# One attention stage reordered: the next group's query projection issued behind attend, and GpSimd's scatters issued by half units

## The chip, the cores and the metric

The kernel runs on one core of a Trainium2 chip. The metric is the device time of one execution in microseconds, the median over runs.

## The reference

A batch of 32 sequences of 128 tokens with 128 features (float32) goes through four layers. Each layer adds a cross-attention of the layer-normed x on a context, and then a mixture of experts of the layer-normed x. Only the third layer's attention (L2) and the routing that follows it matter here:

```python
x = x + _L2_xattn_ref(_layernorm(x), ctx_1024, ctx_1024, mask, W_q, b_q, ...)   # 16 heads of 8
x = x + _L2_ffn_ref(_layernorm(x), centroid, Wg, bg, W1, b1, W2, b2)

# _L2_ffn_ref: for each token the 2 of 8 experts whose centroids are farthest
dist = jnp.sqrt(jnp.maximum(d2, 1e-12))
w, sel = jax.lax.top_k(dist, K)
...
for e in range(E):
    h = jax.nn.silu(xs @ Wg[e] + bg[e]) * (xs @ W1[e] + b1[e])
    out = out + we[:, e:e + 1] * (h @ W2[e] + b2[e])
```

## The kernel before, in words

Every engine runs its own stream, written out by hand, through nine phases (loading and eight stages); a phase ends in a barrier, in which each engine drains and waits for the four others. Semaphores order the work within a phase. `small_heads(l, phase)` is called for layer 0 and for layer 2; the change touches it with l = 2, and two loops of `gated_experts`, the stage behind it.

One tile is one sequence (n = 0 to 31, N = 32), four tiles are a group (g = 0 to 7, NG = 8, j = n mod 4), eight tiles a unit of the routing (UNIT). Keys, queries and values are projected for a group; scores, softmax and the product with the values are made for a tile.

TensorE's order for tile n is: a piece of the group's work on bank M, one for each j (`turn_rows` and, in layer 0, `project_q` at j = 0, `project_v` at j = 1, `output` at j = 2, `turn` at j = 3); `mask_turned(n)` (the mask into the four banks T = quad, once Exp of n-1 is through); `mask_scores(n+2, 0)`; `turn_max(n+1)` (L579, the transposed maximum, once VectorE's `split_max` has it); `turned(n)` (L595 and L601, the transposed scores with the maximum subtracted); `scores(n+2, 0)` (L567); `attend(n-1)` (L618, with the logits of the routing L500 in some tiles); `project_k` at j = 3 (L525); `mask_scores(n+2, 1)` (L155) and `scores(n+2, 1)`. The banks S = pair hold half of the heads of tile n+2 and have one copy, so the mask of one half waits until VectorE's `maximum` (L765) of the other half has read them.

ScalarE follows with evacuations of M (`evac_v`, `evac_turn`, `evac_rows`, `evac_q` at L698, `evac_k` at L687), `turned_max` (L714) and the two Exp of a tile (L745). M is one bank for all of this, so `project_v(g+1)` waits for `evac_q(g+1)`, `project_q` for the bank's earlier users.

VectorE makes `maximum`, `split_max` (L773, L775), `normalise` (L781, L783), the residual and the moments of the layer norm, and, from group 2 on, the routing of finished groups: `rows_normal` (L327) writes the normed rows `xr` and needs `rstd` from GpSimd, `route` chooses the two experts of a unit and finds their rows in the table `tokens_by_expert`, ending with rows_ready.

GpSimd makes `masked` (L889, four tensor_scalar, the keys of a group times head masks, from `kf` once `evac_k` has written it), `residual` (L895, x plus a constant row, once x_done says that x is final), `rstd_of` (L262, once stats_ready says so) and `scatter` (L414): two indirect DMAs for each tile, which write its rows to the places of its two experts. The first 16 tiles are scattered within this stage, one tile at a time from n = 16 on, the other 16 at the start of `gated_experts`.

Of the kernel before, what the change touches and what calls it, by code (L numbers as in the profile page):

```python
# [21 lines left out]
B = 32  # L22
G = 4
NG = B // G
# [49 lines left out]
def program(nc, t, out):  # L74
    ctx = ExitStack()
    with ctx:
# [183 lines left out]
        def rstd_of(pool, first):  # L260

            return pool.tensor_tensor(rstd[:, ds(first, G)], var_eps[:, ds(first, G)], neg_half[:], ALU.pow)  # L262
# [36 lines left out]
        UNIT = 2 * G  # L299
# [109 lines left out]
            dve.tensor_copy(where_i[:, :, mine], where)  # L409
            return dve.drain()  # L410

        def scatter(pool, n):
            for i in range(2):
                pool.indirect_dma_start(by_tile, bass.IndirectOffsetOnAxis(ap=where_i[:, i, n:n + 1], axis=0),  # L414
                                        xr[:, n, :], None).then_inc(routed, 16)

        def small_heads(l, phase):
            s = twin_sems("heads8", (
# [67 lines left out]
            def tensor(pe):  # L486
# [162 lines left out]
                for n in range(N):  # L649
                    g, j = divmod(n, G)  # L650
                    if j == 0 and routes(g):
                        turn_rows(g - 2)
                    if j == 0 and g + 1 < NG and l == 0:
                        project_q(g + 1, M)
                    elif j == 1 and g + 1 < NG:
                        project_v(g + 1, M)
                    elif j == 2 and g >= 1:
                        output(g - 1)
                    elif j == 3 and g + 2 < NG:
                        turn(g + 2)  # L660
                    mask_turned(n)
                    if n + 2 < N:
                        mask_scores(n + 2, 0)
                    if n + 1 < N:
                        turn_max(n + 1)
                    if j == 0 and g + 1 < NG and l == 2:
                        project_q(g + 1, M)
                    turned(n)
                    if n + 2 < N:
                        scores(n + 2, 0)  # L670
                    if n >= 1:
                        attend(n - 1)
                    if j == 3 and g + 2 < NG:
                        project_k(g + 2, M)
                    if n + 2 < N:
                        mask_scores(n + 2, 1)
                        scores(n + 2, 1)
# [4 lines left out]
            def scalar(act):  # L682
# [46 lines left out]
                for n in range(N):  # L729
                    g, j = divmod(n, G)  # L730
                    if j == 0 and routes(g):
                        evac_rows(g - 2)
                    if j == 0 and g + 1 < NG and l == 0:
                        evac_q(g + 1, M[:])
                    elif j == 1 and g + 1 < NG:
                        evac_v(g + 1, M[:])
                    elif j == 3 and g + 2 < NG:
                        evac_turn(g + 2)
                    if n + 1 < N:
                        turned_max(n + 1)  # L740
                    if j == 0 and g + 1 < NG and l == 2:
                        evac_q(g + 1, M[:])
                    act.wait_ge(s["st_ready"], n + 1)
                    for p in range(2):
                        act.activation(probs[n % 2][:, 8 * p:8 * p + 8, :].rearrange("p h q -> p (h q)"),  # L745
                                       T[:, 1024 * p:1024 * p + 1024], ACT.Exp).then_inc(s["st_free"], 1)
                    if j == 3 and g + 2 < NG:
                        evac_k(g + 2, M[:])
                barrier(act, phase)
# [135 lines left out]
            def gpsimd(pool):  # L885
# [52 lines left out]
                        pool.wait_ge(s["stats_ready"], g + 1)  # L938
                        rstd_of(pool, g * G)
                else:  # L940
                    for n in range(N):
                        g, j = divmod(n, G)
                        if j == 0 and 2 <= g + 1 < NG:
                            masked(g + 1)
                        if n == 10:
                            clear_twins(pool, "pipelines", "experts")
                        if n == 16:
                            pool.wait_ge(blanked, 1 + 16 * FILLS)
                        if j == 2 and 2 <= g + 1 < NG:
                            residual(g + 1)  # L950
                        if j == 3 and g >= 1:
                            pool.wait_ge(s["stats_ready"], g)
                            rstd_of(pool, (g - 1) * G).then_inc(s["rstd_ready"], 1)
                        if n >= 16:
                            pool.wait_ge(s["rows_ready"], (n - 16) // UNIT + 1)
                            pool.wait_ge(s["pv_ready"], n)
                            scatter(pool, n - 16)
                    pool.wait_ge(s["stats_ready"], NG)
                    rstd_of(pool, (NG - 1) * G)
                barrier(pool, phase)  # L960

            return sync, tensor, scalar, vector, gpsimd
# [1010 lines left out]
        def gated_experts(phase):  # L1973
# [286 lines left out]
            def gpsimd(pool):  # L2260
# [5 lines left out]
                pool.iota(steps[:, TILES:TILES + B], pattern=[[P, B]], base=0, channel_multiplier=0)  # L2266
                pool.iota(lane, pattern=[[1, 1]], base=0, channel_multiplier=1)
                pool.drain().then_inc(fw_in[2], 16)
                for n in range((K - 1) * UNIT, K * UNIT):
                    scatter(pool, n)  # L2270
                pool.wait_ge(s["rows_ready"], 1)
                for n in range(K * UNIT, B):
                    scatter(pool, n)

                def root(i):
                    part = slice(i * B // 4, (i + 1) * B // 4)
# [518 lines left out]
```

## Time and profile before

| | |
|---|---|
| median of 3 runs | 2052.46 us (2047.74 to 2059.97) |
| the profiled execution | 2059.97 us, its span 2058.3 us |
| TensorE matmuls busy | 1766.2 us (86%) |
| VectorE busy | 1080.7 us (53%) |
| ScalarE busy | 911.1 us (44%) |
| GpSimd busy | 666.2 us (32%) |
| the stage that is changed | about 929 to 1233 us of the span |

Engines in the rows: PE is TensorE's matmuls, PEld its weight loads, DVE VectorE, ACT ScalarE, POOL GpSimd, SP SyncE; a q behind the name is the engine's sequencer. L567 is line 567 of the kernel. An entry in brackets is the idle time of the engine before the instruction and what released it; "issue" means that nothing the profile shows was waited for. The granted clock is given as a share of 2.4 GHz.

### The profile page before, as it was taken

The numbers are of one execution on the slowest core, as the hardware profiler recorded it, in microseconds if no ns is written. First come the engines' busy times: TensorE is split into PE (matmuls) and PEld (weight loads), VectorE is DVE, ScalarE is ACT, GpSimd is POOL, SyncE is SP. The second block draws the span as 40 slices with busy tenths as digits, with TensorE's granted clock in tenths as the row PEclk, the third lists the DMA queues.
The fourth block names the chain that finished last, engine by engine and source line by source line (L and its number), as shares of the span: only waits on it lengthen the run. The fifth ranks groups of instructions, "written<-read, shape, count | busy, mean of one in ns | idle before, by whom it ended". The sixth has DMA issues, their size and how long they took to land.

```text
span 2058.3 us, 48585 instructions
## 1 busy us (share of the span) xinstructions
PE 1766.2 (86%) x18884; PEld 1264.6 (61%) x18884; DVE 1080.7 (53%) x3087; ACT 911.1 (44%) x2496; POOL 666.2 (32%) x664
## 2 busy tenths in 40 slices
PE   6999985688569999997999972999089999999988
PEld 3555563566448778883555542999056666666763
DVE  4666657576441122214566762666445555555558
ACT  2333320576334444432333321776446565555625
POOL 3233201567311111103214436555413333333315
PEclk8999986788669999997999995999589999999979
DMA  5000000000000000007220001222400000000001
GB/s 172 7 13 7 2 2 10 26 17 1 6 1 2 2 2 1 1 1 279 112 75 18 18 18 48 62 59 54 118 22 6 6 6 1 7 6 1 2 1 41
DMA packets 48830, 63.59 MB, mean 31 GB/s; under 512 B 8106, under 2 KB 37701, under 8 KB 48349
## 3 DMA queue, kind: packets, MB, share of 16 engines
q1 hardware_dynamic: 44253, 51.98, 8.0%
q0 software_dynamic: 4352, 8.47, 1.3%
q8 instruction: 159, 2.61, 0.5%
q14 instruction: 66, 0.54, 0.1%
HBM read 32.29 MB, written 28.65 MB: 30 GB/s over the span
## 4 chain that ended last, share of the span: by engine, by line
PE 59%; issue 9%; DVE 7%; POOLq 3%; POOL 3%; DVEq 1%; DMA 1%; ACT 1%; SPq 1%; ACTq 0%
PE single L1786 5%; PE quad L1774 5%; PE pair L567 3%; PE single L618 3%; PE single L2084 2%; PE quad L2067 2%; PE quad L2073 2%; PE pair L2445 2%; PE quad L595 2%; PE quad L2445 2%; PE pair L1733 2%; PE single L2457 2%; PE quad L2422 2%; DVE arena L765 2%; PE quad L2471 1%
## 5 line engine op out<-in xcount | busy, mean ns | idle before, releaser
L2678 POOL TENSOR_TENSOR arena<-arena 128x512 f32<-128x512 f32 x128 | 130.4, 1040 | 313.0 <-DVE arena L2601 313.0
L765 DVE TENSOR_REDUCE arena<-pair 128x8 f32<-128x1024 f32 x128 | 156.7, 1224 | 140.4 <-PE pair L567 138.5
L262 POOL TENSOR_TENSOR rstd<-var_eps,neg_half 128x4 f32<-128x4 f32 (+1 forms) x64 | 68.4, 1068 | 325.2 <-DVE var_eps L258 241.9
L1844 ACT ACTIVATE arena<-quad,arena 128x256 f32<-128x256 f32 x256 | 111.0, 475 | 103.6 <-PE quad L1774 103.6
L745 ACT ACTIVATE arena<-quad 128x1024 f32<-128x1024 f32 x128 | 124.1, 1022 | 71.4 <-PE quad L601 67.1
L889 POOL TENSOR_SCALAR arena<-arena 128x512 f32<-128x512 f32 x56 | 86.8, 1565 | 200.2 <-ACT arena L687 200.1
L567 PE MATMUL pair<-arena 32*128 32x512 f32 x512 | 146.6, 650 | 0.0
L1927 DVE TENSOR_TENSOR arena<-single,arena 128x512 f32<-128x512 f32 x32 | 22.1, 691 | 216.3 <-PE single L1786 216.3
L2538 ACT ACTIVATE arena<-pair,arena 128x128 f32<-128x128 f32 x256 | 90.9, 380 | 90.9 <-DVE arena L2596 90.9
L1774 PE MATMUL quad<-arena,wide 128*128 128x256 f32 x512 | 125.0, 393 | 4.9 <-issue 4.1
L2538 ACT ACTIVATE arena<-quad,arena 128x128 f32<-128x128 f32 x256 | 90.9, 381 | 75.9 <-DVE arena L2596 75.9
L1786 PE MATMUL single<-wide,arena 128*64 128x128 f32 x2048 | 123.9, 275 | 0.0
L1786 PEld LDWEIGHTS single<-wide,arena 128*64 128x64 f32 x2048 | 110.7, 137 | 15.9 <-issue 11.0
L1774 PEld LDWEIGHTS quad<-arena,wide 128*128 128x128 f32 x512 | 95.7, 195 | 22.0 <-issue 8.9
L2282 POOL DMA_INDIRECT outputs_by_choice<-arena x72 | 71.0, 986 | 84.4 <-DVE arena L2228 67.4
L1954 POOL TENSOR_TENSOR arena<-arena 128x512 f32<-128x512 f32 x32 | 34.8, 1095 | 167.1 <-DVE arena L1908 167.1
L2120 ACT ACTIVATE arena<-quad,arena 114x128 f32<-114x128 f32 x216 | 63.5, 366 | 54.2 <-PE quad L2067 47.7
L414 POOL DMA_INDIRECT tokens_by_expert<-arena x64 | 62.8, 982 | 75.0 <-PE single L618 38.0
L781 DVE RECIPROCAL arena<-single 128x128 f32<-128x128 f32 x64 | 61.2, 957 | 47.8 <-PE single L618 37.3
L2219 DVE SCALAR_TENSOR_TENSOR arena<-quad,arena 114x128 f32<-114x128 f32 x216 | 62.6, 344 | 44.0 <-ACT arena L2120 27.9
L714 ACT ACTIVATE arena<-single 128x128 bf16<-128x128 bf16 x64 | 17.7, 277 | 151.2 <-PE single L579 150.8
L618 PEld LDWEIGHTS single<-arena 128*32 128x32 f32 x2048 | 52.4, 109 | 49.2 <-issue 48.6
(493 smaller groups left out, 4401.3 us busy)
## 6 DMA issues: line engine op xcount, KB each, us to landing
tokens_by_expert<-arena SPq DMA_DIRECT2D x22, 780.0 KB, 8.7
arena<-in_ctxT SPq DMA_DIRECT2D x32, 256.0 KB, 2.9
arena<-tokens_by_expert SPq DMA_DIRECT2D x72, 65.0 KB, 1.8
wide<-in_w SPq DMA_DIRECT2D x2, 2048.0 KB, 9.9
arena<-outputs_by_choice SPq DMA_DIRECT2D x16, 256.0 KB, 5.3
wide<-in_wgu SPq DMA_DIRECT2D x1, 2736.0 KB
x<-in_x SPq DMA_DIRECT2D x4, 512.0 KB, 7.5
out_x<-x SPq DMA_DIRECT2D x8, 256.0 KB, 2.3
```

The costliest lines, as they stand in the source:

```text
L567: mm = pe.matmul(S[:, r * 512:(r + 1) * 512], qT[g % 2][rows, j * P:(j + 1) * P], kv[g % 2][rows, j, :, :].rearrange("p a k -> p (a k)"), ...
L618: mm = pe.matmul(O[strip(c), k * P:(k + 1) * P], lhs(h), probs[m % 2][:, h, :], start=(a == 0), stop=(a == 3), skip_group_check=True)
L745: act.activation(probs[n % 2][:, 8 * p:8 * p + 8, :].rearrange("p h q -> p (h q)"), T[:, 1024 * p:1024 * p + 1024], ACT.Exp).then_inc(s["s ...
L765: dve.tensor_reduce(mx[m % 2][:, 8 * p:8 * p + 8], S[:].rearrange("p (h k) -> p h k", h=8), AX.X, ALU.max).then_inc(s["s_free"], 1)
L889: mm = pool.tensor_scalar(kv[g % 2][:, :, a, :], kf[g % 2], kmask[:, a:a + 1], None, ALU.mult)
L1774: pe.matmul(bank[2 + f][:, 0:G * K], w1[:, e, f * P:(f + 1) * P], exT[u][:, e, :], start=True, stop=True).then_inc(s["h_ready"], 1)
L1786: mm = pe.matmul(bank[6 + pair % 2][K * r:K * r + K, j * P:(j + 1) * P], h1T[e % 4][:, f, j * K:(j + 1) * K], w2[:, e, f, :], start=(f == ...
L1844: act.activation(h1T[e % 4][:, f, :], bank[2 + f][:, 0:G * K], ACT.Gelu_apprx_tanh, bias=b1c[:, e, f:f + 1]).then_inc(s["h_evac"], 1)
L2282: pool.indirect_dma_start(done, bass.IndirectOffsetOnAxis(ap=back_i[:, n:n + 1], axis=0), ysb[n % SLOTS], None, bounds_check=2 * B * P - 1 ...
L2445: mm = pe.matmul(S[o][:, r * 512 + i * P:r * 512 + (i + 1) * P], qT[g % 2][rows, 4 * o + i, j * P:(j + 1) * P], kT[g % 2][rows, 4 * o + i, ...
L2538: mm = act.activation(probs[t % 3][:, i, :], S[t % 2][:, i * P:(i + 1) * P], ACT.Exp, bias=minus_max[t % 3][:, i:i + 1], accum_out=total[t ...
L2678: pool.tensor_tensor(part, part, inv[t % 3][:, 4 * r:4 * r + 4].unsqueeze(2).broadcast_to([P, 4, P]), ALU.mult).then_inc(s["norm_ready"], 1)
```

## The change

In the stage with l = 2, `project_q(g+1)` of TensorE goes from ahead of `turned(n)` to behind `attend(n-1)`, and `evac_q(g+1)` of ScalarE from ahead of the two Exp to behind them. GpSimd's loop goes over groups and not over tiles: `masked(g+2)`, then the eight indirect DMAs of four tiles, then `residual(g+2)` and `rstd_of` of group g. The scatters no longer wait for pv_ready of each tile. `scatter` takes a unit and a half.

```diff
-        def scatter(pool, n):
-            for i in range(2):
-                pool.indirect_dma_start(by_tile, bass.IndirectOffsetOnAxis(ap=where_i[:, i, n:n + 1], axis=0),
-                                        xr[:, n, :], None).then_inc(routed, 16)
+        def scatter(pool, k, half):
+            first = k * UNIT + half * G
+            for n in range(first, first + G):
+                for i in range(2):
+                    pool.indirect_dma_start(by_tile, bass.IndirectOffsetOnAxis(ap=where_i[:, i, n:n + 1], axis=0),
+                                            xr[:, n, :], None).then_inc(routed, 16)
@@ tensor
-                    if j == 0 and g + 1 < NG and l == 2:
-                        project_q(g + 1, M)
                     turned(n)
                     if n + 2 < N:
                         scores(n + 2, 0)
                     if n >= 1:
                         attend(n - 1)
+                    if j == 0 and g + 1 < NG and l == 2:
+                        project_q(g + 1, M)
@@ scalar
-                    if j == 0 and g + 1 < NG and l == 2:
-                        evac_q(g + 1, M[:])
                     act.wait_ge(s["st_ready"], n + 1)
                     for p in range(2):
                         act.activation(probs[n % 2][:, 8 * p:8 * p + 8, :].rearrange("p h q -> p (h q)"),
                                        T[:, 1024 * p:1024 * p + 1024], ACT.Exp).then_inc(s["st_free"], 1)
+                    if j == 0 and g + 1 < NG and l == 2:
+                        evac_q(g + 1, M[:])
@@ gpsimd
-                    for n in range(N):
-                        g, j = divmod(n, G)
-                        if j == 0 and 2 <= g + 1 < NG:
-                            masked(g + 1)
-                        if n == 10:
+                    for g in range(NG):
+                        if g + 2 < NG:
+                            masked(g + 2)
+                        if g == 2:
                             clear_twins(pool, "pipelines", "experts")
-                        if n == 16:
+                        if g == 3:
                             pool.wait_ge(blanked, 1 + 16 * FILLS)
-                        if j == 2 and 2 <= g + 1 < NG:
-                            residual(g + 1)
-                        if j == 3 and g >= 1:
-                            pool.wait_ge(s["stats_ready"], g)
-                            rstd_of(pool, (g - 1) * G).then_inc(s["rstd_ready"], 1)
-                        if n >= 16:
-                            pool.wait_ge(s["rows_ready"], (n - 16) // UNIT + 1)
-                            pool.wait_ge(s["pv_ready"], n)
-                            scatter(pool, n - 16)
-                    pool.wait_ge(s["stats_ready"], NG)
-                    rstd_of(pool, (NG - 1) * G)
+                        if 3 <= g < 7:
+                            k = (g - 3) // 2
+                            pool.wait_ge(s["rows_ready"], k + 1)
+                            scatter(pool, k, (g - 3) % 2)
+                        if g + 2 < NG:
+                            residual(g + 2)
+                        pool.wait_ge(s["stats_ready"], g + 1)
+                        rstd_of(pool, g * G).then_inc(s["rstd_ready"], 1)
@@ gated_experts, gpsimd
-                for n in range((K - 1) * UNIT, K * UNIT):
-                    scatter(pool, n)
+                for half_unit in range(2):
+                    scatter(pool, K - 1, half_unit)
                 pool.wait_ge(s["rows_ready"], 1)
-                for n in range(K * UNIT, B):
-                    scatter(pool, n)
+                for half_unit in range(2):
+                    scatter(pool, K, half_unit)
```

## Rows read from the trace of the kernel before

**Rows 1.** Busy time in two stretches: PE, PEld, DVE, ACT, POOL, clock, DMA, GB/s.
```profile
929.00:970.00 41.00, 32.75 (x267) 15.79 (x271) 17.85 (x41) 11.41 (x18) 15.41 (x17) 0.68 0.72 273
970.00:1200.00 230.00, 219.85 (x3947) 133.25 (x3943) 148.61 (x346) 78.86 (x111) 75.42 (x61) 1.00 0.17 65
```

**Rows 2.** Waits of TensorE, 965 to 1228 us: total, times, longest.
```profile
PE pair L155 <- DVE arena L765: 6.7, 18, 0.8
PE single L579 <- DVE arena L775: 2.8, 8, 0.7
...
PE single L618 <- issue: 0.9, 3, 0.3
```

**Rows 3.** Chain of waits at the first tile: start, duration, what.
```profile
957.40 1.68 PE single L534 x2
959.08 1.10 PE quad L595 x32
...
960.41 0.93 PE pair L567 x4
961.36 1.23 DVE arena L765
962.64 0.41 PE pair L155 x4
```

**Rows 4.** Chain of waits at tile 16.
```profile
1090.97 0.97 PE single L534 x2
...
1094.17 1.88 PE single L618 x64
...
1097.04 0.34 PE pair L155 x4
1097.38 1.06 PE pair L567 x4
```

**Rows 5.** VectorE's instructions at tile 16: the second maximum.
```profile
1098.48 1.23 DVE L765 TENSOR_REDUCE arena<-pair 128x8 f32<-128x1024 f32 x1
```

**Rows 6.** ScalarE's instructions at tiles 16 and 19.
```profile
1091.98 0.69 ACT L698 ACTIVATE arena<-single,acol 128x512 f32<-128x512 f32 x1 [0.69 <-PE single L534]
1093.31 1.94 ACT L745 ACTIVATE arena<-quad 128x1024 f32<-128x1024 f32 x2 [0.64 <-PE quad L601]
...
1121.08 0.69 ACT L687 ACTIVATE arena<-single,acol 128x512 f32<-128x512 f32 x1 [1.90 <-PE single L525]
```

**Rows 7.** GpSimd's instructions, groups 4 and 5.
```profile
1088.18 6.19 POOL L889 TENSOR_SCALAR arena<-arena 128x512 f32<-128x512 f32 x4 [2.46 <-ACT arena L687]
...
1099.58 0.96 POOL L414 DMA_INDIRECT tokens_by_expert<-arena  x1 [0.30 <-issue]
...
1108.60 1.27 POOL L895 TENSOR_TENSOR arena<-x,arena 128x512 f32<-128x512 f32 x1 [0.93 <-DVE x L809]
...
1116.45 1.04 POOL L262 TENSOR_TENSOR rstd<-var_eps,neg_half 128x4 f32<-128x4 f32 x1 [1.10 <-DVE var_eps L821]
...
1123.15 6.20 POOL L889 TENSOR_SCALAR arena<-arena 128x512 f32<-128x512 f32 x4
```

**Rows 8.** TensorE's instructions: turn_max at tiles 16 and 20.
```profile
1090.74 0.23 PE L579 MATMUL single<-identb,arena 128*128 128x128 bf16 x1 [0.25 <-DVE arena L775]
...
1124.82 0.23 PE L579 MATMUL single<-identb,arena 128*128 128x128 bf16 x1 [0.65 <-DVE arena L775]
```

**Rows 9.** Chain of waits at the barriers behind this stage and the next.
```profile
1229.43 3.78 POOLq L132
...
1476.38 9.61 POOLq L132
```

**Rows 10.** Next stage: one of 32 scatters; VectorE's gaps, first and last of seven.
```profile
1258.77 1.35 POOL L414 DMA_INDIRECT tokens_by_expert<-arena  x1 [0.30 <-issue]
...
1251.97 0.15 DVE L2171 COPY arena<-arena 128x1 f32<-128x1 f32 x1 [0.45 <-issue]
...
1262.47 0.20 DVE L2189 CAST arena<-arena 128x72 int32<-128x72 f32 x1 [1.17 <-issue]
```

## Prediction

> **What bounds the kernel now.** The change touches one stage of eight, the third layer's small-head attention (l = 2), so I read its place first, by busy time in stretches. [rows 1] has two of them: in the opening 41 us (929 to 970) TensorE is busy 32.75 us at a mean granted clock of 0.68, and in the next 230 us it is busy 219.85 us at a clock of 1.00, with VectorE at 148.61, ScalarE at 78.86 and GpSimd at 75.42. So in the long middle TensorE is the bound, at 96%, and no other engine is near. The second view is what TensorE waits for between 965 and 1228 us. [rows 2] shows the two kinds that recur: 6.7 us in 18 waits of the mask matmuls for the maximum over scores (L765), and 2.8 us in 8 waits of turn_max for split_max (L775). These are all that a new order can win in the middle; nothing there waits for GpSimd. The third view is the chain of waits, read at the first tile and at tile 16 (a first tile of a group), and the fourth the instructions of single engines at the same places.
>
> **Part 1: project_q goes behind attend.** Its two matmuls take 0.97 us at tile 16 [rows 4]. They are executed in either order, so they cost the same; a gain can only come where TensorE is idle after the new place and not after the old one.
>
> At the first tile it is. There is no attend at n = 0, so after scores(2,0) TensorE waits through the maximum: the scores start at 960.41 and take 0.93, the maximum runs from 961.36 for 1.23, and the mask starts at 962.64 [rows 3]. With project_q out of the way, turned(0), the scores and the maximum start earlier, and project_q is executed while VectorE reduces. Bounds of the gain: 0.97 us, what the two matmuls take at the upper clock level [rows 4], and 1.28 us, the whole of the maximum and its semaphore. It now takes 1.68 us [rows 3], as TensorE is then partly at its lower level of 1.2 GHz, but that slow stretch would fall on turned(0) instead, so 1.68 is not the prize. I take 1.0 us, near the lower end.
>
> At the other six places (groups 1 to 6) attend, 1.88 us long, already stands between scores(n+2,0) and the mask that needs its maximum, and covers the 1.23 us reduction. What is left is that VectorE's normalise starts before project_q and not after it. That is worth nothing: today, at tile 16, maximum(18,1) starts at 1098.48 on VectorE [rows 5] and the scores that it needs end at 1097.38 + 1.06 = 1098.44 [rows 4]. A head start for normalise takes at most those 0.04 us away, six times, 0.2 us; below it is nothing. I take 0.1. The wait of 0.25 us ahead of project_q and the 0.18 us one ahead of it stay, as both are for work that comes before either place.
>
> **Part 2: evac_q goes behind the two Exp.** On ScalarE evac_q takes 0.69 us and now sits in the shadow of turned(n), since the Exp start at 1093.31 with TensorE as releaser [rows 6]. Moving it frees nothing there. What is queued behind it: project_v of the next tile waits for it, as both use bank M. After project_q ends, evac_q needs 0.69 us and two semaphores of about 0.05; on TensorE stand in that time a mask (0.34) and scores (1.06) [rows 4], 1.40 us. So 0.6 us of cover is left, and the wait costs nothing. The Exp are long over by then: they start some 0.97 us sooner than today and take 1.94, and attend and project_q take 2.85. Without that cover the price would be some 0.8 us at each of seven places, 5.5 us.
>
> **Part 3: GpSimd by groups.** The numbering of the loop shifts: iteration g now waits for the end of group g on masked(g+2) and then works during group g+1. So masked, residual and rstd are asked for the same data at the same time as now. What changes is the scatters: sixteen waits for pv_ready go, and eight indirect DMAs follow each other behind masked. One takes 0.96 us and 0.30 to the next [rows 7]; eight are 10.1 us. In group 4 masked(5) starts at 1088.18 and takes about 6.2 us (6.19 in a row of this kind, the fifth of them ends at 1094.4), so the scatters end near 1104.5. Next in the queue is residual(5), which VectorE's x releases only at 1108.60, and rstd at 1116.45 [rows 7]. The bunch fits with 4 us to spare, and rstd, for which VectorE's rows_normal waits, is on time. No scatter of these 16 tiles is read before the next stage, whose own first 32 scatters stay as they are. The number of indirect DMAs is the same.
>
> A gain is found at masked. In group 5 the last pair of scatters of the tile before stands in front of it: evac_k ends at 1121.08 + 0.69 = 1121.77 [rows 6], masked(6) starts at 1123.15 [rows 7], 1.38 late. It then lies on VectorE's split_max, and turn_max waits 0.65 us on TensorE, against 0.25 in group 4 where masked was on time [rows 8]. Group 6 repeats it, so there are two such places. After the change the scatters are long done, masked starts with evac_k and both should look like group 4: 2 x 0.40 = 0.8 us. The bounds are 0 and 0.8.
>
> Here a page bears on it. The Trainium skill, "SBUF — State Buffer", section "SBUF: two separate sides", says that a VectorE operation with two SBUF inputs and a GpSimd one that reads SBUF lock each other out for a whole instruction. By that rule L775 would wait in group 4 too, since one of the four masked instructions is then under way, and this term would be near nothing, the sum 1.1 us. The 0.25 against 0.65 speaks against so plain a reading. It has a rival of its own below.
>
> **The end of the stage.** GpSimd's drain at the barrier shows 3.78 us from 1229.43, of which its last rstd is about 1.04; the drain of the next stage shows 9.61, of which about 1.0 [rows 9]. It would be tempting to book 2.7 us as a gain, as the last scatters now end 25 us earlier. But in the later stage the last indirect DMA lies 31 us before its drain, and the excess is still there; 2.7 us for 32 indirect DMAs and 8.6 us for 104 are both 0.08 us for each, and the number does not change. I take 0, and 2.7 as the bound.
>
> **The sum.** 1.0 + 0.1 + 0.8 = 1.9 us less, out of a profiled execution of 2059.97 us (span 2058.3 and 1.7 around it), thus 2058.1. That execution was the slowest of three, 7.5 us over the median of 2052.46, so against the median I forecast 2052.5 - 1.9 = 2050.6 us, 0.1%. A measurement of this kernel tells about 0.5% (10 us) from no change, and the three runs shown differ by 12 us, so the likeliest finding is no change that can be told.
>
> **Rivals.**
> - The end gives more: the drain follows from how recent the scatters are (2.7), and the three short stalls of attend without a releaser, 0.9 us [rows 2], which lie among the last scatters, go too. For it: both places lie beside scatters that move away. Against: the count of 0.08 each, and equal scatters at 1098 to 1210 that stalled nothing. It gives 2050.6 - 3.6 = 2047.0 us.
> - Without the masked part: VectorE's split_max is held in groups 5 and 6 wherever masked lies on it. Against it speaks group 4. It gives 2052.5 - 1.1 = 2051.4.
> - Nothing at all: besides that, the first tile's project_q finds no room, as ScalarE's table load for Exp comes elsewhere and holds something. It gives 2052.5.
> - Slower, by the bunches: where GpSimd issues indirect DMAs back to back, in the next stage, VectorE shows seven gaps without a releaser, the first 0.45 and the last 1.17, 6.6 us in all within 40 us [rows 10]. Four bunches of 10.1 us are 40 us too. If each gap fell on TensorE's path, the result is 2050.6 + 6.6 = 2057.2. It decides once 1.9 us of them, a third, are on the path. Against it: from 1235 to 1251 the same bunch left VectorE undisturbed, and outside the odd groups, where routing loads VectorE, TensorE seldom waits for it. The Trainium skill, "DMA: Bandwidth & Descriptors", section "Queues, rings and completion order", has each DMA engine alternate between queues by packets, which would let scatter traffic delay other transfers such as instruction loads; no row here shows this.
> - Much slower: the bunch runs over and holds rstd. The slowest indirect DMA of the next stage took 1.35 + 0.30 us [rows 10]; eight such are 13.2 us and would end at 1107.6, still ahead of 1108.60. Past 2.6 us each, rstd would come late in three groups; at 3 us each that is about 3 us each, 10 us in all, 2060.6.
>
> **How the numbers follow.** Forecast 0.53, more at the end 0.12, without the masked part 0.10, nothing 0.10, gaps by the bunches 0.11, rstd late 0.04. All but the last lie within 0.5% by their mechanism; the spread of the medians puts some of each outside. That gives faster by over 0.5% 0.07, within 0.5% 0.87, slower 0.06. The range reaches from the first rival less 3 us, for the spread of a median, to the gaps by the bunches, 2044 to 2057.
>
> **What would show it.** In the changed kernel's trace: at the first tile L534 between scores and the mask, and the wait for L765 there down from 1.3 to about 0.3 us; L534 at later groups directly behind attend or the logits, with L541 not waiting for ScalarE; four bunches of eight indirect DMAs at 1.26 us; masked starting 0.1 us after evac_k in groups 5 and 6 and turn_max waiting 0.25 there; the drain still near 3.8. I would be wrong if project_v waits for evac_q, if rstd follows a scatter directly, or if gaps without a releaser appear on TensorE or VectorE beside the bunches.

## The result and the profile after

Before: 2054.76 us, median of 4 runs. After: 2085.98 us, median of 4 (the lowest is 2079.97; one of them, of 3014.78 us, was disturbed: it counts in this median, but not in the ratio). The ratio is 1.0154, 95% interval 1.0127 to 1.0181: slower by 1.5%, some 32 us, outside the range of 2044 to 2057. The change moved seven small pieces on two engines and 32 DMAs on a third, and the 32 DMAs cost it all.

The same two stretches of the profile after, which answer to [rows 1]; columns as there.

```profile
929.00:970.00 41.00, 34.52 (x391) 17.53 (x389) 19.20 (x36) 12.44 (x18) 10.13 (x8) 0.78 0.82 321
970.00:1200.00 230.00, 213.86 (x3547) 128.41 (x3551) 135.83 (x326) 71.89 (x102) 73.62 (x59) 0.95 0.13 49
```

In 230 us TensorE now gets through 3547 matmuls, not 3947, and its mean clock is 0.95, not 1.00. VectorE's, ScalarE's and GpSimd's work in the window has gone down too. So no engine has become the bound: all of them wait at times. The waits of the profile after say what for, from 965 to 1243 us for TensorE and VectorE and from 1080 to 1245 us for ScalarE: total, times, longest.

```profile
PE pair L155 <- DVE arena L767: 9.3, 17, 3.4
PE quad L597 <- issue: 5.0, 8, 1.1
...
PE quad L603 <- issue: 1.6, 4, 0.5
...
DVE arena L783 <- remote: 15.7, 3, 8.7
...
ACT arena L712 <- remote: 10.1, 1, 10.1
ACT arena L707 <- remote: 8.6, 2, 4.3
ACT arena L716 <- remote: 7.7, 3, 3.1
```

Against [rows 2], TensorE has new waits of the kind "issue" in L597 and L603 (L595 and L601 before), which means that it waited for nothing that the profile shows. VectorE and ScalarE have waits named "remote", which on one core can't be another core: again something that the records don't hold. (The kernel before has one such wait, 4.3 us of ScalarE; more on it below.) The next two fences show where. First GpSimd's instructions in group 4 (columns as in [rows 7]), the third to seventh of the eight DMAs left out:

```profile
1081.34 6.20 POOL L891 TENSOR_SCALAR arena<-arena 128x512 f32<-128x512 f32 x4 [2.46 <-ACT arena L689]
1087.72 1.25 POOL L416 DMA_INDIRECT tokens_by_expert<-arena  x1 [0.19 <-issue]
1089.27 0.96 POOL L416 DMA_INDIRECT tokens_by_expert<-arena  x1 [0.30 <-issue]
...
1096.86 0.96 POOL L416 DMA_INDIRECT tokens_by_expert<-arena  x1 [0.30 <-issue]
1108.49 1.27 POOL L897 TENSOR_TENSOR arena<-x,arena 128x512 f32<-128x512 f32 x1 [10.66 <-DVE x L811]
```

Then TensorE's instructions at the same time:

```profile
1093.60 1.15 PE L597 MATMUL quad<-arena 32*128 32x128 f32 x27
1094.91 0.39 PE L597 MATMUL quad<-arena 32*128 32x128 f32 x2 [0.16 <-issue]
1095.64 0.27 PE L597 MATMUL quad<-arena 32*128 32x128 f32 x1 [0.34 <-issue]
1096.36 0.37 PE L597 MATMUL quad<-arena 32*128 32x128 f32 x1 [0.45 <-issue]
...
1097.79 0.30 PE L603 MATMUL quad<-arena 32*128 32x128 bf16 x2 [0.48 <-issue]
1098.50 0.26 PE L603 MATMUL quad<-arena 32*128 32x128 bf16 x1 [0.41 <-issue]
1099.20 0.52 PE L603 MATMUL quad<-arena 32*128 32x128 bf16 x11 [0.44 <-issue]
```

The bunch lies from 1087.72 to 1097.82. For its first 7 us TensorE runs as ever. From 1094.91 it gets a few matmuls every 0.7 us or so, where 27 had just gone by in 1.15 us, and 1.4 us after the bunch it is whole again (eleven at once at 1099.20). Then its clock is low for a while (granted 0.82 from 1099 to 1113): the four matmuls of L569 take 1.79 us, 0.90 with the full clock, and the 64 of L620 3.08, 1.88 in [rows 4]. L597 and L603 are through at 1099.7; at their usual 1.3 us they would have been at 1094.9. So 4.8 us of stall and 2.1 of clock make the 6.7 us (within 0.2) by which this iteration gets longer, below. The last bunch, from 1201.42 to 1211.31, hits all three. TensorE is slowed from 2.7 us into it, in the second half of attend (L620):

```profile
1204.10 0.42 PE L620 MATMUL single<-arena,ones_cols 128*32 128x128 f32 x4 [0.30 <-issue]
...
1205.59 0.29 PE L620 MATMUL single<-arena,ones_cols 128*32 128x128 f32 x1 [0.32 <-issue]
```

VectorE and ScalarE stand still. Their first instructions behind the bunch:

```profile
1212.82 0.96 DVE L783 RECIPROCAL arena<-single 128x128 f32<-128x128 f32 x1 [8.70 <-remote]
...
1212.97 0.60 ACT L712 ACTIVATE arena<-single 128x512 f32<-128x512 f32 x1 [10.06 <-remote]
```

The attend that this L783 needs had ended at 1205.88, seven microseconds before it began. When the trouble begins thus differs from bunch to bunch, and so does the engine that it holds.

How long an iteration of the tile loop takes, from the turn_max in it to that of the next (iteration n executes turn_max(n+1)), gives the price of each bunch:

| iteration | before | after | more |
|---|---|---|---|
| 17 | 7.7 | 14.4 | 6.7 |
| 20, 21 | 9.7, 8.6 | 10.5, 14.4 | 6.6 |
| 24, 25 | 9.7, 7.7 | 11.2, 14.4 | 8.2 |
| 27, 28 | 7.8, 8.6 | 16.5, 10.5 | 10.6 |
| 16 to 29 in all | 120.05 | 151.75 | 31.7 |

The other iterations are equal within 0.4 us, and 31.7 us is 0.0154 of 2055. The whole loss lies in four places, each beside a bunch.

### The profile page after: what moved, and what is told of

It is laid out like the page before. It is cut to its first block, busy times and chain, and to the rows that moved or that the text cites. A ratio compares the mean times of both kernels' runs of the same rounds, so it can differ in the third digit from the quotient of the medians.

```text
span 2076.9 us, 48570 instructions
## 1 busy us (share of the span) xinstructions
PE 1774.7 (85%) x18884; PEld 1265.7 (61%) x18884; DVE 1080.3 (52%) x3087; ACT 912.0 (44%) x2496; POOL 666.4 (32%) x664
## 4 chain that ended last, share of the span: by engine, by line
PE 58%; issue 10%; DVE 7%; POOLq 3%; POOL 3%; DVEq 1%; DMA 1%; ACT 1%; SPq 1%; another core or an unknown queue 1%; ACTq 0%
PE single L1784 5%; PE quad L1772 5%; PE pair L569 3%; PE single L620 3%; PE single L2082 2%; PE quad L2065 2%; PE quad L2071 2%; PE quad L597 2%; PE pair L2443 2%; PE pair L1731 2%; DVE arena L767 2%; PE quad L2443 2%; PE single L2455 2%; PE quad L2420 2%; PE quad L2469 1%
## 5 line engine op out<-in xcount | busy, mean ns | idle before, releaser
L569 PE MATMUL pair<-arena 32*128 32x512 f32 x512 | 152.3, 673 | 0.3 <-issue 0.3
L783 DVE RECIPROCAL arena<-single 128x128 f32<-128x128 f32 x64 | 61.3, 957 | 64.2 <-PE single L620 41.4
L597 PE MATMUL quad<-arena 32*128 32x128 f32 x2048 | 83.2, 294 | 5.3 <-issue 5.0
L1952 POOL TENSOR_TENSOR arena<-arena 128x512 f32<-128x512 f32 x32 | 34.9, 1099 | 164.8 <-DVE arena L1906 162.7
L620 PEld LDWEIGHTS single<-arena 128*32 128x32 f32 x2048 | 53.8, 112 | 52.2 <-issue 49.0
```

The costliest lines, as they stand in the source:

```text
L569: mm = pe.matmul(S[:, r * 512:(r + 1) * 512], qT[g % 2][rows, j * P:(j + 1) * P], kv[g % 2][rows, j, :, :].rearrange("p a k -> p (a k)"), ...
L597: pe.matmul(T[:, r * 512 + a * P:r * 512 + (a + 1) * P], kv[g % 2][strip(r), j, a, :], qT[g % 2][strip(r), j * P:(j + 1) * P], start=False ...
L620: mm = pe.matmul(O[strip(c), k * P:(k + 1) * P], lhs(h), probs[m % 2][:, h, :], start=(a == 0), stop=(a == 3), skip_group_check=True)
```

## The experiments

Twelve kernels. "This" is the median of the experiment; the ratio is to the kernel before on the same chip, with its 95% interval. In a diff, + and - are against the kernel named.

**The order on TensorE and ScalarE, alone (e1).** Kernel before, with only these two moves:

```diff
-                    if j == 0 and g + 1 < NG and l == 2:
-                        project_q(g + 1, M)
                     turned(n)
...
                         attend(n - 1)
+                    if j == 0 and g + 1 < NG and l == 2:
+                        project_q(g + 1, M)
...
-                        evac_q(g + 1, M[:])
                     act.wait_ge(s["st_ready"], n + 1)
...
+                    if j == 0 and g + 1 < NG and l == 2:
+                        evac_q(g + 1, M[:])
```

> Theory B (the eight back-to-back indirect DMAs of GpSimd stall the other engines): this kernel has the new places of project_q and evac_q and the old GpSimd loop, so it is not slower: ratio to before 0.998 to 1.001, about 1 us less. Theory O (the new order on TensorE and ScalarE causes the loss): ratio about 1.015.

Measured: 2053.11 us, ratio 0.9994 (0.9978 to 1.0011). Iterations 16 to 29 take 119.9 us, before 120.05. The order costs nothing that can be told.

**GpSimd's loop, alone (e2).** Kernel after, with project_q and evac_q back at their old places (the same diff, reversed).

> The new GpSimd loop with the old places of project_q and evac_q. Theory B: the whole loss is here, ratio 1.012 to 1.018. Theory O: ratio 1.000. If both parts are needed together, neither this nor the kernel with the order alone is slower by 1%.

Measured: 2087.65 us, ratio 1.0143 (1.0116 to 1.017). With e1 this puts the loss wholly on GpSimd's loop. Its waits from 965 to 1243 us:

```profile
DVE arena L783 <- remote: 34.6, 4, 10.5
ACT arena L707 <- remote: 32.6, 3, 10.9
```

Here it is mostly VectorE and ScalarE that are held, and TensorE only through them: with another phase between bunch and tile the stall takes another engine, at about the same price (iterations 16 to 29: 35.8 us more, in after 31.7).

**Pairs and fours in place of eights (e3 and e4).** Kernel after, with a wait for pv_ready before every tile's pair, or before every second tile (n % 2):

```diff
             for n in range(first, first + G):
+                if attended is not None and n % 1 == 0:
+                    pool.wait_ge(attended, n + 16)
                 for i in range(2):
```

> The changed kernel with the wait for pv_ready put back before each tile's two scatters, inside the loop by groups. Theory B: the loss is gone, ratio 0.998 to 1.002. Theory L (the loop by groups holds masked, residual or rstd back, whatever the pace of the DMAs): ratio stays near 1.015.

> As the paced one, with the wait only before every second tile, so four indirect DMAs back to back, 5 us. Theory B with a stall in proportion to time in bunches: still a large part of the loss, ratio about 1.010. Theory B with a store of instructions that must run out first: the first stall of the changed kernel began 7 us into its bunch, so bunches of 5 us cost little, ratio 1.000 to 1.004.

Measured: pairs 2081.72 us, ratio 1.013 (1.0107 to 1.0154); fours 2068.23 us, 1.0065 (1.0039 to 1.0092). The pairs miss what was expected of them (0.998 to 1.002) and look like a blow to the theory, until GpSimd's instructions in that kernel are read (scatter is L418, residual L899, masked L893):

```profile
1113.15 0.96 POOL L418 DMA_INDIRECT tokens_by_expert<-arena  x1 [5.36 <-PE single L622]
1114.41 0.96 POOL L418 DMA_INDIRECT tokens_by_expert<-arena  x1 [0.30 <-issue]
1115.40 1.27 POOL L899 TENSOR_TENSOR arena<-x,arena 128x512 f32<-128x512 f32 x1
1116.62 1.05 POOL L262 TENSOR_TENSOR rstd<-var_eps,neg_half 128x4 f32<-128x4 f32 x1
1117.67 3.12 POOL L893 TENSOR_SCALAR arena<-arena 128x512 f32<-128x512 f32 x2
```

Residual, rstd and masked stand back to back behind the last pair: my wait made them late. VectorE's rows_normal waits for that rstd:

```profile
1117.70 2.54 DVE L327 TENSOR_SCALAR arena<-x,mean,rstd 128x128 f32<-128x128 f32 x4 [5.47 <-POOL rstd L262]
```

It is slow besides (2.54 us, elsewhere 1.11), and masked is under way beside it. Iterations 17 and 18 are 7.6 us each, as without a bunch, but 19 and 20 take 15.1 and 13.7 instead of 9.2 and 9.7. So this run took one fault away and put in another, the "rstd late" of my rivals, here by my own edit. It shows no stall in the two iterations with pairs alone, and what late pieces of GpSimd cost; it doesn't show the time of a kernel with pairs. The fours are cleaner: iterations 17 and 19 take 1.1 us more each, and the other fours 0.4 to 1.3. Iteration 29 takes 12.4 instead of 8.9, at a granted clock of 0.61 from 1203 to 1215.5 us; e7 below, which has no bunch, shows 11.9 in the same place (clock 0.63), so these 3.5 us can't be put down to the fours.

**A pause after each indirect DMA (e5).** Kernel after, with other work of GpSimd behind each one, in the four bunches of this stage (the memset fills a buffer that nobody reads):

```diff
+                    if spaced:
+                        pool.memset(spare[:, 2 * (n % 2) + i, :], 0.0)
+                        pool.drain()
```

> The changed kernel with a memset of 600 words and a drain of GpSimd behind each indirect DMA of the stage, so that the same eight follow each other at about 2 us instead of 1.26, and the bunch takes 16 us. Theory B1 (engines get no instructions or messages while GpSimd is inside an indirect DMA, and one pause is enough to let a refill through): the loss falls to under a third, ratio 1.000 to 1.005. Theory B2 (what counts is how long the whole bunch lasts): the loss grows, ratio 1.018 or more. Theory L (the loop by groups itself): no change, 1.015.

Measured: 2073.6 us, ratio 1.005 (1.0023 to 1.0077). One indirect DMA now comes every 3.2 us. Of the waits named "issue" or "remote" from 1080 to 1245 us only such are left on TensorE, VectorE and ScalarE as e1 has too (1.5 us before an output matmul is the longest); most of what is lost is in iterations 20, 27 and 28 (13.5, 13.7, 12.6 us; before 9.7, 7.8, 8.6), where a bunch of some 26 us has made residual and rstd late again. The stalls go when the DMAs no longer follow each other. (Memset and drain were added together; which of them would do isn't shown.)

**Two bunches of sixteen (e6).** Kernel after, with both halves of a unit at g = 3 and g = 5.

> The changed kernel with two bunches of sixteen instead of four of eight. Losses so far: 0 us for a bunch of 2.2 us, about 1.7 for one of 5 us, about 7.8 for one of 10 us. If an engine that runs out is held to the end of the bunch, a bunch of 20 us costs about 18, and two of them about 36 us: ratio 1.017. If the loss goes by the number of indirect DMAs alone, 31 us, 1.015. If each bunch costs one refill of fixed size, half of the loss: 1.0075.

Measured: 2091.99 us, ratio 1.0153 (1.0119 to 1.0187). The same 32 DMAs, the same loss: iterations 16 to 29 take 35.5 us more, nearly all in 17 (26.6 us) and in 24 and 25 (12.8 and 22.4). TensorE under the first bunch, which lasts from 1091.22 to 1111.40:

```profile
1098.50 0.26 PE L597 MATMUL quad<-arena 32*128 32x128 f32 x1 [0.46 <-issue]
...
1109.93 0.31 PE L603 MATMUL quad<-arena 32*128 32x128 bf16 x3 [2.53 <-issue]
1112.06 0.26 PE L603 MATMUL quad<-arena 32*128 32x128 bf16 x1 [1.82 <-issue]
1112.77 0.31 PE L603 MATMUL quad<-arena 32*128 32x128 bf16 x2 [0.45 <-issue]
1113.49 1.01 PE L569 MATMUL pair<-arena 32*128 32x512 f32 x1 [0.41 <-issue]
```

Again some 7 us of peace, and then a dribble that goes on until 2 us after the bunch.

**The traffic, without GpSimd (e7).** Kernel of e1; the hardware queue of SyncE writes the same rows of the same tiles, eight transfers in a row at each of four places, to a tensor that nobody reads, on top of all that the kernel does:

```diff
+                for n in range(b * G, b * G + G):
+                    for i in range(2):
+                        at = (2 * n + i) * P
+                        sp.dma_start(copy[at:at + P, :], xr[:, n, :]).then_inc(copied, 16)
```

> The kernel with the new order on TensorE and ScalarE and the old GpSimd loop, and beside it SyncE's hardware queue writes the same rows of the same four tiles, eight transfers of 128 rows of 520 bytes back to back, to a tensor that nobody reads, at the start of groups 4 to 7. The traffic is that of the bunches. Theory T (the DMA engines are taken by the rows and instruction loads stand behind them): slower as the changed kernel, about 1.015. Theory B (it is GpSimd's making of them): 0.998 to 1.003.

Measured: 2062.33 us, ratio 1.0006 (0.9989 to 1.0024). The transfers of the rows don't do it. (They go to rows in order, not to scattered ones.)

**GpSimd's DMAs: a quarter of the rows, and all of them (e8 and e9).** Kernel of e1 and its pairs; at the start of groups 4 to 7 GpSimd adds eight indirect DMAs back to back to the unread tensor (in the second kernel with all 128 rows: `where_i[:, i, m:m + 1]` and `xr[:, m, :]`):

```diff
+                        if n >= 16 and j == 0:
+                            pool.wait_ge(s["rows_ready"], (n - 16) // UNIT + 1)
+                            for m in range(n - 16, n - 12):
+                                for i in range(2):
+                                    pool.indirect_dma_start(
+                                        copy, bass.IndirectOffsetOnAxis(ap=where_i[0:32, i, m:m + 1], axis=0),
+                                        xr[0:32, m, :], None).then_inc(copied, 16)
```

> As the one before, but the copies are made by GpSimd, eight back-to-back indirect DMAs at the start of groups 4 to 7, each of 32 rows instead of 128. If the loss goes with rows or bytes, it is a quarter or less, ratio 1.000 to 1.005; if with GpSimd's time in the instruction (the same 0.96 us if that is fixed), ratio about 1.012 to 1.016, as full bunches.

> The kernel of e1 (its own pairs of scatters stay), to which GpSimd adds, at the start of groups 4 to 7, eight indirect DMAs back to back of whole 128-row tiles into a tensor that nobody reads: four times the rows of e8 in the same number of instructions. Theory by GpSimd's time: eight of 1.26 us and the two that stand behind them give bunches of about 12 us, so the loss is that of e8 or a little more, ratio 1.020 to 1.030. Theory by rows and bytes: four times e8's loss, ratio above 1.06, or, if e8 was something of its own, a ratio below 1.010.

Measured: a quarter of the rows 2108.1 us, ratio 1.0236 (1.0215 to 1.0256); all rows 2102.46 us, 1.022 (1.0183 to 1.0257). The intervals overlap. Four times the bytes, the same loss. An indirect DMA of 32 rows keeps GpSimd 0.86 us, one of 128 rows 0.96, each with 0.30 behind it, and in both kernels the pair that stands behind (at the last bunch: ahead) joins the bunch and makes it ten. GpSimd's instructions in the kernel with all rows, the last of its own eight and the first of the pair:

```profile
1101.28 0.96 POOL L955 DMA_INDIRECT copy_of_rows<-arena  x1 [0.31 <-issue]
1102.55 0.96 POOL L416 DMA_INDIRECT tokens_by_expert<-arena  x1 [0.30 <-issue]
```

**The same rows by GpSimd's plain DMAs (e10 and e11).** As above, with all rows, but not indirect:

```diff
+                                    at = (2 * m + i) * P
+                                    pool.dma_start(copy[at:at + P, :], xr[:, m, :]).then_inc(copied, 16)
```

> As e9, but the added copies are plain DMAs with fixed target rows, made by GpSimd on the same queue, not indirect ones. Theory that any DMA whose descriptors GpSimd makes itself does the harm while they follow one another: ratio 1.012 to 1.030, with waits named issue and remote on the other engines during the bunches. Theory that it is the indirect form alone: ratio 0.998 to 1.004 and none of these waits.

Measured: 2061.8 us, ratio 1.0029 (1.0012 to 1.0045), with iterations 16 to 29 at 121.9 us. But eight plain ones take GpSimd only 4.57 us, as short as a bunch of four. And "none of these waits", as expected of the indirect form alone, isn't quite so. Behind the second and the third eight, where a pair follows them at once, TensorE shows the dribble in small:

```profile
1131.32 0.27 PE L603 MATMUL quad<-arena 32*128 32x128 bf16 x3 [0.26 <-issue]
1132.05 0.34 PE L603 MATMUL quad<-arena 32*128 32x128 bf16 x9 [0.47 <-issue]
```

To have the plain ones alone for as long as a bunch, twenty in place of eight (`for i in range(5)`):

> As e10, but twenty plain DMAs of GpSimd at the start of each of the groups 4 to 7 in place of eight, since e10's bunch was only 4.6 us long, as short as those of e4: now it is about 11.4 us, as long as those of the change. Theory that only indirect DMAs hold the other engines: ratio 0.998 to 1.006, no waits named remote in the bunches, tiles 17, 21, 25, 29 below 10 us each. Theory that a long enough run of any DMAs of GpSimd does it: ratio 1.012 to 1.025 and tile periods above 14 us there.

Measured: 2076.4 us, ratio 1.0095 (1.0076 to 1.0113), between both theories, and this is where the profile decides and the time does not. GpSimd's instructions:

```profile
1091.72 10.92 POOL L956 DMA_DIRECT2D copy_of_rows<-arena  x20
1102.94 1.06 POOL L416 DMA_INDIRECT tokens_by_expert<-arena  x1 [0.30 <-issue]
...
1106.87 0.96 POOL L416 DMA_INDIRECT tokens_by_expert<-arena  x1 [0.30 <-issue]
```

And TensorE's, behind the twenty:

```profile
1105.43 1.35 PE L597 MATMUL quad<-arena 32*128 32x128 f32 x31
...
1107.14 0.26 PE L603 MATMUL quad<-arena 32*128 32x128 bf16 x3 [0.25 <-issue]
1107.89 0.21 PE L603 MATMUL quad<-arena 32*128 32x128 bf16 x1 [0.49 <-issue]
1108.60 0.37 PE L603 MATMUL quad<-arena 32*128 32x128 bf16 x11 [0.49 <-issue]
```

Through 10.92 us of plain DMAs TensorE misses nothing (iteration 17: 7.6 us, before 7.7). It stalls behind them: the twenty had held up the pairs, so that two of these now follow each other as four indirect DMAs, and iteration 18 takes 3.8 us more. The same happens at 22 (1.9 more) and 26 (5.6). That is more than the 1 us of a four in e4. Part of it is clock: behind this four the matmuls of L569 take 1.58 us and those of L620 2.87, behind the first four of e4 0.90 and 1.89. Whether the twenty plain ones ahead add to the stall, as e10's small one hints, isn't shown. The other part of the loss is not here at all, but in GpSimd's drain at the end of the stage:

```profile
1237.59 10.32 POOLq L132
```

That is 6.5 us more than the 3.78 of [rows 9], for 80 DMAs more. Iterations 16 to 29 (10.8 us more) and the drain (6.5) make 17.3 of the 19.5 us. So plain DMAs by themselves don't hold the other engines; they are paid at the next drain.

**The one gain of part 3, without its bunches (e12).** Kernel of e1, scatters in pairs, masked(g+2) ahead of the pair of tile j = 3:

```diff
-                        if j == 0 and 2 <= g + 1 < NG:
+                        if (j == 0 and 2 <= g + 1 < NG) and n < 16:
                             masked(g + 1)
...
                             rstd_of(pool, (g - 1) * G).then_inc(s["rstd_ready"], 1)
+                        if j == 3 and n >= 15 and g + 2 < NG:
+                            masked(g + 2)
                         if n >= 16:
```

> The kernel of e1, with scatters in pairs behind pv_ready as before, and masked(g+2) put ahead of the pair of tile j = 3 from group 3 on: the one gain of the change's third part without its bunches. My theory: turn_max waits 0.25 us in groups 5 and 6 and not 0.65, no bunch, no stall; the time is that of e1 less 0.8 us, ratio 0.997 to 1.001, no difference that can be told. Rival: masked itself, on the same engine and SBUF at the time of VectorE's split_max, costs what it gains, and the wait stays at 0.6.

Measured: 2055.97 us, ratio 1.0007 (0.9992 to 1.0021). turn_max in iteration 20 of this kernel (in iteration 24, at 1154.05, it waits 0.27):

```profile
1118.56 0.23 PE L579 MATMUL single<-identb,arena 128*128 128x128 bf16 x1 [0.26 <-DVE arena L775]
```

In the kernel of e1, whose masked stands where it stood, both wait 0.66. The iterations that end there, 19 and 23, are 0.4 us shorter than in e1, but the two behind them are 0.3 longer: 16 to 29 take 119.7 us, 0.2 less than in e1. So the wait goes, and of the 0.8 us that I had booked for it only some 0.2 arrive, which is too small for the time.

All runs by the length of the runs of indirect DMAs that follow each other at 1.26 us (iterations 16 to 29, less the 120.05 us of before; in the fourth column the drain's excess over 3.78 us, and in the last one the ratio less 1, times 2055):

| kernel | bunches | iterations 16 to 29 | drain | by the ratio |
|---|---|---|---|---|
| e1, e12 | pairs | -0.2, -0.4 | 0 | -1.2, 1.4 |
| e10 | pairs, 8 plain x 4 | 1.9 | 2.6 | 6.0 |
| e4 | 8 of 4 | 9.1 | 0 | 13.4 |
| e11 | some of 4, 20 plain x 4 | 10.8 | 6.5 | 19.5 |
| after, e2 | 4 of 8 | 31.7, 35.8 | 0 | 31.6, 29.4 |
| e6 | 2 of 16 | 35.5 | 0 | 31.4 |
| e8, e9 | 4 of 10 | 46.7, 44.2 | 2.6 | 48.5, 45.2 |

Per bunch that is about 1 us for a bunch of four (5 us long), 8 to 9 for eight (10), 11 to 12 for ten (12.6, and 11.9 with 32 rows), 18 for sixteen (20). From eight on the loss is the length of the bunch less 0 to 2 us. That can be more than the stall itself: in the first bunch of after 4.8 us were stall, and the low clock behind it gave 2.1. e3, e5 and e7 are left out of the table: in e3 and e5 a late rstd is mixed in, and e7 has no bunch on GpSimd.

**What stays open** is what the engines lack in a bunch, and what in the indirect form takes it from them. It is not a semaphore that the profile shows, nor the DMA engines as a whole: in the quarter-row run from 1089 to 1101 the software queue keeps them 7.5% busy and the hardware queue 9.6%. The instructions themselves are a suspect. The queue that loads them (packets, MB, share of the 16 engines), first in before, from 1087.5 to 1098 us:

```profile
q8 instruction: 2, 0.03, 1.1%
```

In the same stretch of after, under the bunch:

```profile
q8 instruction: 1, 0.02, 0.7%
```

And in e1, without a bunch and without a stall, in that stretch too:

```profile
q8 instruction: 1, 0.02, 0.7%
```

The Trainium skill, "Runtime: NRT & Kernel Launch", section "Instruction fetch mechanics", has each engine fetch its instructions in blocks of 16 KiB by a DMA queue of its own, ahead of their use, and calls the cost mostly hidden. The 2 packets and 0.03 MB agree with the size of a block. But their number tells nothing here: e1 gets by with one, and e11 has two under its twenty plain DMAs (1091.7 to 1102.5 us). Their times speak against a late block, as far as the packets on record go. In after none starts from 1099 to 1100 us and the next one between 1100 and 1101, when TensorE had been whole again since 1099.20. So the stall ended without a block. No run here takes the fetches away and keeps the bunch. The dribble of a few matmuls each 0.7 us is unexplained too.

## Why the prediction was wrong

**The step that failed** is in Part 3: from "The bunch fits with 4 us to spare" the sum took the eight back-to-back DMAs at nothing. It shows again in the rival "Slower, by the bunches", to which I gave 0.11 and 6.6 us. The bunch did fit as I had worked it out: eight at 1.26 us, over at 1097.82, residual released at 1108.49 by VectorE, rstd at 1116.23 by VectorE's moments, none behind a scatter. I had looked only at GpSimd's own queue. What stalls is everybody else's, and it costs 31.7 us.

The mechanism was in the rival, the size was not. I had priced four bunches from seven gaps on VectorE in [rows 10], 6.6 us in 40, and then asked what share of them would lie on TensorE's path. Three things were wrong with that. The seven gaps lie within 11 us, 1251.5 to 1262.5, and not over 40; behind them VectorE had nothing to do. That is 0.6 us for each microsecond, an estimate of 24 us for four bunches from the same rows. Second, gaps of one engine show only where it had something to do and was held; they are a lower bound for an engine that streams short instructions all the time. Third, the bunches hold TensorE itself: at 96% busy [rows 1] it has nothing to hide it behind, so some 8 us are lost for each 10, five times my price. The upper bound was to be had from the same rows: an engine held for as long as a bunch lasts is 4 x 10.1 = 40 us, and my range should have had that end. Instead I took as evidence against it a stretch, 1235 to 1251, in which VectorE ran undisturbed. But the trouble begins 7.2 us into the first bunch of after and 2.7 us into the last on TensorE, and some 16 us into the bunch of the next stage on VectorE.

The kernel before even shows the stall beside a pair of its scatters (1215.61 to 1217.82), on TensorE and on ScalarE:

```profile
1217.67 0.39 PE L618 MATMUL single<-arena 128*32 128x128 f32 x3 [0.33 <-issue]
...
1218.61 1.94 ACT L745 ACTIVATE arena<-quad 128x1024 f32<-128x1024 f32 x2 [4.28 <-remote]
```

A second gap of 0.32 us follows at 1218.38. These are two of the three short stalls of [rows 2], which I had in hand. I booked them as a gain of 0.9 us in a rival, since the scatters beside them would move away, and didn't ask what such scatters do when they stand closer.

**The other steps:**

- Part 1. At the first tile project_q is executed under the maximum, and the mask behind it waits 0.27 us, where I said about 0.3. Iteration 0 takes 8.2 us in after and 8.3 in e12, 8.9 before (e1, though, shows 8.9 too). Some 0.6 us where I said 1.0, and not steady from run to run. In the later groups no change can be seen.
- Part 2. I said that project_v would not wait. It waits for evac_q in two places, 0.7 us in all, since ScalarE was held by a bunch. With no bunch, in e1 and e12, nothing is lost.
- Part 3, masked. turn_max in iteration 20 of after, which answers to the second of [rows 8]; in iteration 24, at 1166.13, it waits 0.27 too:

```profile
1124.22 0.23 PE L581 MATMUL single<-identb,arena 128*128 128x128 bf16 x1 [0.27 <-DVE arena L777]
```

From 0.65 to 0.27, twice 0.38, where I said twice 0.40; e12 shows how little of that reaches the time. What got shorter is the second instruction of split_max itself, here in before and then in after:

```profile
1124.18 0.58 DVE L775 SCALAR_TENSOR_TENSOR arena<-arena 128x16 bf16<-128x16 f32 x1
```

```profile
1123.99 0.17 DVE L777 SCALAR_TENSOR_TENSOR arena<-arena 128x16 bf16<-128x16 f32 x1
```

Masked is under way both times. In before its first instruction runs from 1123.15 for about 1.55 us (a quarter of 6.20), and L775 ends at 1124.76, just behind it. In after the second one runs from about 1123.2, and L777, 0.8 us into it, isn't held. The Trainium skill, "SBUF — State Buffer", section "SBUF: two separate sides", would have L775 and L777 wait for the masked instruction under way. The row of before agrees; that of after does not, nor does group 4 in before, where L775 takes 0.17 us from 1090.51. So in these rows it matters when masked starts, and not only that it runs; I had seen only that it was late.

- The end. The drain is 3.76 us though the last scatters are 40 us behind it, [rows 9]'s 3.78. Taking 1.04 off for its rstd, the drains of 32, 64 and 112 DMAs (3.78, 6.40, 10.32) give 0.086, 0.084 and 0.083 us each, indirect or plain; in e5, where each DMA has its own drain, the last one is 1.13. My 0.08 for each holds, and the 2.7 us that I refused were not there.
- "rstd late" did not come by the change, but the experiments ran into it twice: 9.9 us in e3's iterations 19 and 20 (15.1 + 13.7 less 9.2 + 9.7), where residual and masked were late too, against the 3 us a group that I had given it.

## What to carry to other kernels

Don't issue indirect DMAs from GpSimd back to back beside engines that are busy: a pair cost little or nothing here, four about 1 us, and eight or more nearly the whole length of the bunch, on whichever engine sets the pace. The waits that a hand-tuned loop has between such DMAs may be what spreads them; before one is removed, ask what it keeps apart and not only what it delays. A short wait without a releaser beside such a DMA is a sign to be followed up, however small. When a rival's mechanism can't be priced from rows of the same engine, take its whole length as the upper bound.

## What the runs showed of the hardware

- An indirect DMA of GpSimd takes 0.96 us for 128 rows and 0.86 for 32, with 0.30 to the next. Its cost is by instruction. Plain ones take 0.55 us each (20 in 10.92).
- Runs of indirect DMAs hold TensorE, VectorE and ScalarE (four bunches of eight: ratio 1.0154); plain DMAs of GpSimd for 10.92 us (iteration 17 at 7.6 us), or the same rows by SyncE's queue (ratio 1.0006), don't. Indirect ones directly behind plain ones do, from two on (e10: waits of 0.26 and 0.47 us).
- In the profile this looks like "issue" on TensorE and "remote" on VectorE and ScalarE, on a kernel that has one core. Both mean here that the reason is outside the records. (A wait named "remote" alone proves no bunch: before and e1 have one of 4.3 us on ScalarE, beside a pair.)
- VectorE's L775 takes 0.58 us when it starts 1.0 us into the first instruction of masked on GpSimd, and 0.17 when it starts 0.8 us into the second.
- Every DMA that GpSimd issues, of either kind, makes its next drain 0.08 us longer, and did so still when it lay 40 us back.
